# Self attention scores of a decoder layer: f32 products replaced by three f16 products

### What is the reference?

```python
x = _layernorm(resid_stream, ln_w, ln_b)
q = jnp.einsum('bsd,hde->bshe', x, W_q) + b_q      # 16 heads of 64
k = jnp.einsum('bsd,hde->bshe', x, W_k) + b_k
v = jnp.einsum('bsd,hde->bshe', x, W_v) + b_v
scores = jnp.einsum('bqhe,bkhe->bhqk', q, k) * D_HEAD ** (-0.5)
scores = jnp.where(causal, scores, -jnp.inf)
pattern = jax.nn.softmax(scores, axis=-1)
z = jnp.einsum('bhqk,bkhe->bqhe', pattern, v)
attn_out = jnp.einsum('bqhe,hed->bqd', z, W_o) + b_o
```

### What does the change do?

Queries and keys of a batch are evicted by VectorE in f32 as before, but into one buffer that is no longer doubled. ScalarE converts them to f16 (the high parts), GpSimd subtracts these from the f32 values (the low parts, f16), and both parts are kept twice, in the space of the former f32 buffers. Each score is the sum of three f16 products: high by high, high by low, low by high. The order of the new work on ScalarE and GpSimd and the waits are in the diff.

```diff
--- before.py
+++ after.py
@@ -202,8 +202,13 @@
         raw_s = sb("raw_s", [P, 5, P])
 
         raw_gu = sb("raw_gu", [P, 2 * NE * HT, P])
-        qT = raw_gu[:, 0:2 * PAIRS, :].rearrange("p (a t) q -> p a t q", a=2)
+        qk = raw_gu[:, 0:2 * PAIRS, :].rearrange("p (a t) q -> p a t q", a=2)
+        q_halves = raw_gu[:, 2 * PAIRS:4 * PAIRS, :].rearrange("p t q -> p (t q)").bitcast(F16).rearrange(
+            "p (r a t q) -> p r a t q", r=2, a=2, t=PAIRS)
         kT = sb("kT", [P, 2, PAIRS, P])
+        k_halves = kT[:, :, :, :].rearrange("p a t q -> p (a t q)").bitcast(F16).rearrange(
+            "p (r a t q) -> p r a t q", r=2, a=2, t=PAIRS)
+        qk_halves = (q_halves, k_halves)
         v1 = sb("v1", [P, 2, H * E1])
         probs = sb("probs", [P, 4, 512])
         probsT = sb("probsT", [P, 4, 512])
@@ -317,6 +322,7 @@
         sa_xT_in_bank = sem("sa_xT_in_bank"); sa_xT_taken = sem("sa_xT_taken"); sa_x_high = sem("sa_x_high")
         sa_x_low = sem("sa_x_low"); sa_projected = sem("sa_projected"); sa_qk_taken = sem("sa_qk_taken")
         sa_v_taken = sem("sa_v_taken")
+        sa_high = [sem("sa_q_high"), sem("sa_k_high")]; sa_low = [sem("sa_q_low"), sem("sa_k_low")]
         sa_scores = sem("sa_scores"); sa_max = sem("sa_max"); sa_exp = sem("sa_exp")
         sa_sums = sem("sa_sums"); sa_inverse_sums = sem("sa_inverse_sums")
         sa_probs = sem("sa_probs"); sa_pT_in_bank = sem("sa_pT_in_bank"); sa_pT_taken = sem("sa_pT_taken")
@@ -493,6 +499,14 @@
                         pool.wait_ge(sa_inverse_sums, t + 1)
                         pr = probs[:, u, :].rearrange("p (h k) -> p h k", h=HPG)
                         nc.gpsimd.tensor_tensor(pr, pr, bcast(rinv[:, u, :], P), ALU.mult).then_inc(sa_probs, 1)
+                    if g in (1, 2) and valid(1):
+
+                        n, which = b + 1, g - 1
+                        for half in range(2):
+                            own = slice(4 * half, 4 * half + 4)
+                            pool.wait_ge(sa_high[which], 2 * n + half + 1)
+                            nc.gpsimd.tensor_tensor(qk_halves[which][:, 1, n % 2, own, :], qk[:, which, own, :],
+                                                    qk_halves[which][:, 0, n % 2, own, :], ALU.subtract).then_inc(sa_low[which], 1)
                     if valid(2):
                         n = b + 2
                         if g == 0:
@@ -663,6 +677,16 @@
                                                         bias=nmax[:, u, i:i + 1])
                         last.then_inc(sa_exp, 1)
 
+                def high_parts(which):
+                    if valid(1):
+                        n = b + 1
+                        for half in range(2):
+                            own = slice(4 * half, 4 * half + 4)
+                            act.wait_ge(sa_qk_taken, 4 * n + 2 * which + half + 1)
+                            if valid(-1):
+                                act.wait_ge(sa_scores, HALVES * (b - 1) + half + 1)
+                            nc.scalar.copy(qk_halves[which][:, 0, n % 2, own, :], qk[:, which, own, :]).then_inc(sa_high[which], 1)
+
                 for g in steps:
                     if g == 0:
                         copy_transposed(0)
@@ -670,6 +694,7 @@
                         exponentials(1)
                     if g == 1:
                         copy_transposed(1)
+                        high_parts(0)
                         exponentials(2)
                     if g == 2 and valid(-1):
                         n = b - 1
@@ -680,6 +705,7 @@
                             nc.scalar.activation(zT_hi[:, 4 * half:4 * half + 4, :], ps[half][:, :], ACT.Copy,
                                                  scale=Z_SCALE).then_inc(sa_z_high, 1)
                     if g == 2:
+                        high_parts(1)
                         copy_transposed(2)
                         exponentials(3)
                     if g == 3:
@@ -839,16 +865,18 @@
                         n, np_ = b + 1, (parity + 1) % 2
                         for half in range(2):
                             dve.wait_ge(sa_projected, 6 * n + 2 * g + half + 1)
+                            if valid(0):
+                                dve.wait_ge(sa_low[g], 2 * n - 1 + half)
                             tiles = ps[4 + half][:, :].rearrange("p (t q) -> p t q", t=4)
                             own = slice(4 * half, 4 * half + 4)
                             if g == 0:
                                 last = nc.vector.scalar_tensor_tensor(
-                                    out=qT[:, np_, own, :], in0=tiles,
+                                    out=qk[:, 0, own, :], in0=tiles,
                                     scalar=E1 ** -0.5 / (X1_SCALE * W_SCALE), in1=bcast(bq[:, own], P),
                                     op0=ALU.mult, op1=ALU.add)
                             else:
                                 last = nc.vector.scalar_tensor_tensor(
-                                    out=kT[:, np_, own, :], in0=tiles, scalar=1.0 / (X1_SCALE * W_SCALE),
+                                    out=qk[:, 1, own, :], in0=tiles, scalar=1.0 / (X1_SCALE * W_SCALE),
                                     in1=bcast(bk[:, own], P), op0=ALU.mult, op1=ALU.add)
                             last.then_inc(sa_qk_taken, 1)
 
@@ -1173,8 +1201,8 @@
                 for g in steps:
                     if valid(0) and g < HALVES:
 
-                        if g == 0:
-                            pe.wait_ge(sa_qk_taken, 4 * b + 4)
+                        pe.wait_ge(sa_low[0], 2 * b + g + 1)
+                        pe.wait_ge(sa_low[1], 2 * b + g + 1)
                         if g == 1 and not valid(-1):
                             pe.wait_ge(raw_s_taken, 3)
                             pe.wait_ge(quad_weights_ready, 20)
@@ -1190,10 +1218,11 @@
                                 mm(ps[2 * g + a][q, :].rearrange("p (h k) -> p h k", h=HPG), ident_b[r, r],
                                    mask[r, :].unsqueeze(1).to_broadcast([E1, HPG, P]), True, False)
                         for i in range(HPG):
-                            for a in range(2):
-                                r = slice(E1 * a, E1 * a + E1)
-                                last = mm(ps[2 * g + a][:, i * P:(i + 1) * P], qT[r, parity, HPG * g + i, :],
-                                          kT[r, parity, HPG * g + i, :], False, i == HPG - 1)
+                            for k, (u, v) in enumerate(((0, 0), (0, 1), (1, 0))):
+                                for a in range(2):
+                                    r = slice(E1 * a, E1 * a + E1)
+                                    last = mm(ps[2 * g + a][:, i * P:(i + 1) * P], q_halves[r, u, parity, HPG * g + i, :],
+                                              k_halves[r, v, parity, HPG * g + i, :], False, i == HPG - 1 and k == 2)
                         last.then_inc(sa_scores, 1)
                     if g == 2 and valid(-1):
 
```

### What did one profiled run look like?

One profiled execution on the slowest core, in us unless ns is written; L12 is line 12 of the kernel. 1 busy time (PEld: TensorE's weight loads), 2 busy tenths in 40 slices (PEclk: granted clock), 3 DMA queues, 4 the chain that ended last, 5 costly groups with the idle time before them and its releaser, 6 DMA issues.

```text
span 1037.6 us, 29477 instructions
## 1 busy us (share of the span) xinstructions
PE 890.1 (86%) x11511; PEld 709.6 (68%) x11511; DVE 735.6 (71%) x1859; ACT 583.9 (56%) x1367; POOL 522.5 (50%) x909
## 2 busy tenths in 40 slices
PE   4899999999999999689888888888888865988770
PEld 3688888888888888566666666666666644766560
DVE  4888888888888888567778778778778755433352
ACT  2577667767677776556666566666666533422220
POOL 4345544444444455334444754754754645465662
PEclk9899999999999999979999999999999975988995
DMA  9970000000000000000000100100104002222416
GB/s 208 159 193 2 2 2 2 2 2 2 2 2 2 2 3 2 11 12 12 12 12 13 32 23 13 34 25 15 33 19 132 25 18 78 72 74 78 127 35 176
DMA packets 54653, 43.31 MB, mean 42 GB/s; under 512 B 10163, under 2 KB 48362, under 8 KB 54516
## 3 DMA queue, kind: packets, MB, share of 16 engines
q1 hardware_dynamic: 49568, 32.97, 13.4%
q0 software_dynamic: 4608, 8.30, 2.5%
q10 hardware_dynamic: 340, 0.14, 0.1%
HBM read 21.46 MB, written 21.12 MB: 41 GB/s over the span
## 4 chain that ended last, share of the span: by engine, by line
PE 60%; DVE 23%; issue 8%; ACT 3%; DMA 2%; another core or an unknown queue 2%; POOL 1%; SPq 0%; DVEq 0%; POOLq 0%; ACTq 0%
PE ps L1170 50%; DVE nmax L1037 10%; PE ps L1221 7%; DVE kT L937 2%; DVE q_part L937 2%; DMA w_qkv<-in_L_attn_W_v 1%; DVE bst L1063 1%; DVE padded L1081 1%; DMA raw_gu<-y_part 1%; DVE bst L1056 1%; DVE zT L1029 1%; ACT xT_hi L727 1%; DVE padded L1078 1%; PE ps L1502 1%
## 5 line engine op out<-in xcount | busy, mean ns | idle before, releaser
L1037 DVE TENSOR_REDUCE nmax<-ps 128x2 f32<-128x512 f32 x256 | 163.9, 683 | 37.4 <-PE ps L1170 36.5
L734 ACT ACTIVATE probsT<-ps 128x512 f32<-128x512 f32 x256 | 139.5, 601 | 59.8 <-PE ps L1170 57.7
L661 ACT ACTIVATE probs<-ps,nmax 128x128 f32<-128x128 f32 x512 | 142.9, 382 | 10.8 <-DVE nmax L801 10.5
L1170 PE MATMUL ps<-probsT,va 128*32 128x128 f32 x2048 | 138.9, 278 | 5.2 <-ACT zT L739 4.8
L495 POOL TENSOR_TENSOR probs<-probs,rinv 128x512 f32<-128x512 f32 x128 | 133.0, 1039 | 18.8 <-DVE rinv L811 18.8
L655 ACT COPY probsT<-ps 128x512 f32<-128x512 f32 x128 | 75.1, 587 | 87.3 <-PE ps L1221 87.2
L1170 PEld LDWEIGHTS ps<-probsT,va 128*32 128x32 f32 x2048 | 104.7, 111 | 23.6 <-issue 16.6
L801 DVE TENSOR_REDUCE nmax<-ps 128x4 f32<-128x512 f32 x128 | 83.5, 673 | 38.0 <-PE ps L1170 38.0
L626 POOL DMA_INDIRECT y_part<-wo_all,slot_ids x80 | 78.2, 977 | 59.5 <-DVE wo_all L1128 36.4
L1170 PE MATMUL ps<-xT_hi,w 128*128 128x128 f16 x1024 | 98.7, 222 | 5.8 <-DVE raw_gu L845 3.8
L1170 PE MATMUL ps<-xT_lo,w 128*128 128x128 f16 x512 | 91.3, 222 | 0.0
(11 more groups left out here) (224 smaller groups left out, 2190.7 us busy)
## 6 DMA issues: line engine op xcount, KB each, us to landing
slots<-blank SPq DMA_DIRECT2D x1, 5200.0 KB, 43.3
w<-slots SPq DMA_DIRECT2D x16, 325.0 KB
y_part<-blank SPq DMA_DIRECT2D x2, 2048.0 KB, 31.8
ctx_row<-in_ctx SPq DMA_DIRECT2D x32, 128.0 KB
raw_gu<-y_part SPq DMA_DIRECT2D x16, 256.0 KB
out_x<-x_all SPq DMA_DIRECT2D x8, 256.0 KB, 4.1
y_part<-wo_all,slot_ids POOLq DMA_INDIRECT x80
slots<-rows,slot POOLq DMA_INDIRECT x64
```

The costliest lines, as they stand in the source:

```text
L661: last = nc.scalar.activation(probs[:, u, i * P:(i + 1) * P], ps[u][:, i * P:(i + 1) * P], ACT.Exp, bias=nmax[:, u, i:i + 1])
L734: last = nc.scalar.activation(probsT[:, 2 * (t % 2) + a, :], ps[2 + a][:, :], ACT.Exp)
L1037: last = nc.vector.reduce_max(nmax2[:, b % 2, t:t + 2, l + a], ps[a][:, :].rearrange("p (t k) -> p t k", t=2), AX_X, negate=True)
L1170: return nc.tensor.matmul(o, l, r, start=start, stop=stop, **kw)
```

### How fast was the old version?

| | us |
|---|---|
| median of 3 executions | 1031.72 (1031.46 to 1033.61) |
| profiled execution, its own time | 1039.75 |
| its span in the trace | 1037.6, mean granted clock 0.948 |
| TensorE busy in the span | 890.1 (86%) |
| VectorE busy | 735.6 (71%) |
| ScalarE busy | 583.9 (56%) |
| GpSimd busy | 522.5 (50%) |

### What was expected?

TensorE was taken to bound self attention; its 0.85 us saving per batch, less ScalarE's 0.3 to 0.4 and GpSimd's 0.1 to 0.2, left 0.38, about 12 us over 31 batches: 1020 us, range 1008 to 1036.

### Did it help?

The edit cost 0.87% of the run time.

| | before | after |
|---|---|---|
| median of 4 executions | 1031.59 us | 1040.78 us |
| ratio, 95% interval | | 1.0087 (1.0058 to 1.0116) |
| profiled execution, its own time | 1039.75 us | 1039.97 us |
| its span in the trace | 1037.6 us | 1038.2 us |
| one batch of self attention, first scores to first scores | 12.38 us | 12.54 us |

The kernel became slower by 0.9% where 1.1% faster was forecast. The two profiled executions have nearly the same span, because the profiled one of before was 8 us slower than its median; what can be compared in them is the self attention, which ends 6.0 us later. The 31 batches at 0.16 us more make 5.0 us of that. The difference of the medians, 9.2 us, has an interval that begins at 6 us; anything above the 6 us is not explained here.

A forecast was written before the change was run, and what follows sets the result against it.

The forecast's parts named there:

- TensorE bounds the self attention before: Self attention of the kernel before: TensorE is the limit, busy for all 100 of 100 us.
- the f16 products start 27 ns apart and 24 take 0.66 us: Score products on TensorE, each half batch: 24 f16 products take 0.66 us, 0.43 less than the 8 f32 products' 1.09.
- whose work the forecast took to be out of the way: VectorE in self attention: its work stays as it is, 10.4 us a batch.
- The term of 0.85 us: TensorE's saving on the score products: 0.85 us per batch, its own work falling to 11.5 us.
- the forecast batch: One batch of self attention: about 12.0 us, 0.38 less than before; 31 batches give about 12 us.
- the conversions put the copy 0.3 to 0.4 us behind TensorE: ScalarE: the keys' two conversions, ahead of the copy freeing the transposes' only bank, put it 0.3 to 0.4 us behind.
- a conversion costs 0.5 to 0.55 us of ScalarE: ScalarE: four 512-wide conversions add 2.0 to 2.2 us per batch, judged from two such evictions at 1.09 us.
- a subtraction costs what the multiply does, 1.04 us: GpSimd: four 512-wide subtractions at 1.04 us each raise its work per batch from 5.9 to 10.0 us.
- GpSimd's chain adds 0.1 to 0.2 us: GpSimd: subtractions ahead of the multiply whose result TensorE transposes after the next scores, counted at 0.1 to 0.2 us.
- the strongest way to the other side: Conversions at 0.6 us, subtractions at 1.2, both chains outrun TensorE's saving: 12.6 us a batch, near 1039 us; slower given 0.16.

### Why the forecast of a faster kernel was wrong

The change replaces f32 score products by three f16 products each, and pays for them with four conversions on ScalarE and four subtractions on GpSimd in every batch. The forecast was 1020 us; the kernel took 1040.78 us, and 1031.59 before (ratio 1.0087, 1.0058 to 1.0116).

**The main cause.** A batch of self attention takes 12.54 us, 12.38 before, because TensorE must wait for GpSimd: its four subtractions (4.5 us a batch) stand in its fixed order ahead of a multiply whose result TensorE transposes right after the next scores. The trace shows a closed ring of 12.54 us, 9.05 of them GpSimd's with no wait for another engine. With the subtractions cut to a column the batch fell to 12.25 us and the kernel to 0.9986 of the one before (0.9964 to 1.0009); with all work kept and only VectorE's statistics moved out of the ring it fell to the same 12.25 us (ratio 1.001, 0.999 to 1.003). With the conversions cut instead the batch did not move: 12.55 us, ratio 1.0077.

**The account of a batch.** Before 12.38. With the conversions and the subtractions both cut to a column, which leaves TensorE's side alone: 11.95, a gain of 0.43 (kernel at 0.9892). ScalarE's conversions, which delay the copy that frees the transposes' bank: 0.30 more, 12.25. GpSimd's ring: 0.29 more, 12.54. The batches account for 5.0 of the 9.2 us by which the kernel became slower; the self attention ended 6.0 us later in the profiled executions, and the rest stays open.

**What the forecast said, point by point.**

- That TensorE bounds the self attention before: right, it was busy for all 100 of 100 us.
- That the f16 products start 27 ns apart and 24 take 0.66 us, so that a batch gives back 0.85 us: half right. The spacing was met (24 products inside 0.84 us, of which the last one's own length is 0.22), but 0.78 us pass from the first product to the transposes behind, so the two halves gave 0.62 us and not 0.85. A further 0.2 us went to the transpose of the normalised input, where TensorE had overtaken VectorE, whose work the forecast took to be out of the way. The term of 0.85 us measured 0.43, and this is the most mis-sized term of the sum: it alone moves the forecast batch from 12.0 us to over 12.4.
- That the conversions put the copy 0.3 to 0.4 us behind TensorE: right, 0.30.
- That a conversion costs 0.5 to 0.55 us of ScalarE: right, two occupy it for 1.03 us (with the subtractions cut, the first starts at 248.15 and the copy behind the second at 249.18).
- That a subtraction costs what the multiply does, 1.04 us, and that GpSimd's chain adds 0.1 to 0.2 us: this step failed. Two subtractions take 2.24 us in the chain, where the multiply takes 1.0. GpSimd's delay was put down as one more term beside TensorE's saving, without a working for its 0.1 to 0.2 us; it measured 0.29 on top of the conversions. Followed round to the next batch, the chain closes: the first multiply waits for the inverse root, this for VectorE's statistics, these for the query evictions, these for TensorE's projection, and this stands behind the transposes that wait for the last multiply. Such a ring has a length of its own, 12.54 us, and nothing that TensorE saves on the scores, which are not in it, shortens it. An estimate from the same rows: with four subtractions at the 1.04 us of the forecast, 4.16 us and not the 4.47 of the trace, the ring would be 12.23 us long, just under the 12.25 that the conversions set, and the batch still not at 12.0.
- That the strongest way to the other side was both chains outrunning TensorE's saving, at 12.6 us a batch and 1039 us: half of it happened. GpSimd's chain did outrun the saving, at 12.54 us, with 1.12 us a subtraction where 1.2 was put. ScalarE's did not: a conversion took 0.52 us and not 0.6, and its chain alone leaves 12.25, under the 12.38 of before. That 1039 lies near the measured 1040.78 us is in part luck, since 12.54 us a batch account for 5.0 us of the 9.2. The forecast gave a slower kernel a chance of 0.16, and its range ended at 1036 us.

The Trainium skill has the price of the subtraction: GPSIMD Engine Reference, section 3.1, puts a two-input elementwise instruction at about 2.6 cycles an element, and section 1 the clock at 1.2 GHz; an estimate from these is 1.11 us for 512 elements. The trace agrees for the subtraction (1.12 us from one to the next) and not for the multiply with its broadcast operand (1.00 us).

### What carries over to other kernels?

An engine at 47% has room for work only where its order has it: before placing work there, follow the chain from the instruction that the limiting engine waits for, backwards through all engines until it comes round to itself, and compare the length of that ring with the period hoped for. When the limiting engine becomes faster, every ring and every wait that its work had hidden counts in full; here ScalarE's conversions (0.30 us) and VectorE's late normalised input (0.2 us) stood close behind GpSimd's ring. An order that looks late is worth moving only if nothing that waits for the thing moved back ends in the same place: the copy that frees the transposes' bank, put ahead of the conversions of the keys, made the batch 12.82 us instead of 12.54, since GpSimd's subtractions and its last multiply then waited for the conversions.

### What did the runs show of the hardware?

- A subtraction of f16 from f32 into f16, 128x512, took GpSimd 1.16 us (1.12 from one to the next); the multiply of the same width in f32 with a broadcast operand 1.04 (1.00). At 128x128 the order is the other way round: 0.43 us for the f16 subtraction, 0.45 to 0.46 for an f32 addition.
- An instruction of VectorE took longer while GpSimd was at a subtraction. The normalisation of the input (a TENSOR_SCALAR, 128x128, f32) takes 0.34 us in the kernel before, and with the subtractions cut, where GpSimd stands idle beside it; 0.49 us in the changed kernel, with 0.41 of them beside a subtraction; 0.68 us with the statistics moved to the head of the batch, with 0.6 beside one. It lies in none of the rings above. VectorE's sums of the probabilities kept their length, 0.65 to 0.69 us, in all of these runs. No run took the cause apart.
- f16 products of 64 partitions that alternate between the two halves of the partitions start 27 ns apart (24 in 0.84 us, each 0.216 us long), as those of 32 partitions did (8 in 0.40 us); the 24 weight loads took 0.67 us in all. This agrees with what the Trainium skill says in TensorE: Matmul & The Clock Gate, Part 3, The mechanism, that weight loads overlap running matmuls when the row groups differ. Behind the 24 some 0.12 us pass before the transposes, which use all rows, begin; no run took that gap apart.
- The granted clock was 1.00, the full 2.4 GHz, from 200 to 300 us in every run: in the changed kernel with TensorE busy for 97.2% of the time, and for 92.7% with the statistics moved and the copy put ahead of the conversions of the keys.
